# Fewer powers in a quantised stage, and its turns and second evacuation by channel halves

## What was changed

The first of the stage's two powers computes only the square root (two columns, not four); the inverse scale is now a reciprocal on DVE of the floored root. PE turns the scaled x and w channel half by channel half, waiting for one half at a time. After the rounding, ACT evacuates the turned w in two halves, and PE's products take the first halves of the channels for both outputs, then the second. The last sublayers and the second quantised product are as before.

```diff
-        ratio, root, ratio2, root2 = tile("ratio", 2, KD), tile("roots", 2, KD), tile("ratio2", 2), tile("roots2", 2)
+        ratio, root, ratio2, root2 = tile("ratio", KD), tile("roots", KD), tile("ratio2", 2), tile("roots2", 2)
...
@@ POOL
-            eng.tensor_tensor(root[:, :, :], ratio[:, :, :], nm.halves[:, :, :], ALU.pow).then_inc(root_r, 1)
+            eng.tensor_tensor(root[:, :], ratio[:, :], nm.halves[:, 0, :], ALU.pow).then_inc(root_r, 1)
...
@@ PE
             for bank, o, ready in ((XB, 0, xs_op), (WB, 1, ws_op)):
-                eng.wait_ge(ready, 2)
-                for r in range(2):
-                    for k in range(KD):
+                for k in range(KD):
+                    eng.wait_ge(ready, k + 1)
+                    for r in range(2):
                         mm = eng.transpose(bank[:, r * D + k * P:r * D + (k + 1) * P], OP[:, 2 * o + k, r * P:(r + 1) * P],
                                            nm.ident[:, :])
                 mm.then_inc(tp_r, 1)
...
             for bank, o in ((XB, 0), (WB, 1)):
                 eng.wait_ge(q2_r, o + 1)
-                for r in range(2):
-                    for k in range(KD):
+                for k in range(KD):
+                    for r in range(2):
                         mm = eng.transpose(bank[:, k * S + r * P:k * S + (r + 1) * P], Q2[:, 2 * o + r, k * P:(k + 1) * P],
                                            nm.ident[:, :])
-                mm.then_inc(tb_r, 1)
+                    if k == KD - 1 or bank is not XB:
+                        mm.then_inc(tb_r, 1)
...
             eng.wait_ge(qtx_r, 1)
-            eng.wait_ge(qtw_r, 1)
-            for o in range(2):
-                for k in range(KD):
+            for k in range(KD):
+                eng.wait_ge(qtw_r, k + 1)
+                for o in range(2):
                     mm = eng.matmul(GU[:, o * S:(o + 1) * S], QT[:, 2 + k, o * P:(o + 1) * P], QT[:, k, :],
-                                    start=(k == 0), stop=(k == KD - 1))
-            mm.then_inc(gu_r, 1)
+                                    start=(k == o == 0), stop=(k == KD - 1), skip_group_check=True)
+                    if k == KD - 1:
+                        mm.then_inc(gu_r, 1)
...
@@ ACT
-            eng.wait_ge(tb_r, 2)
-            eng.activation(QT[:, 2:4, :], rows(WB), ACT.Copy, bias=-MAGIC).then_inc(qtw_r, 1)
+            eng.wait_ge(tb_r, 1 + KD)
+            for k in range(KD):
+                eng.activation(QT[:, 2 + k, :], WB[:, k * S:(k + 1) * S], ACT.Copy, bias=-MAGIC).then_inc(qtw_r, 1)
...
@@ DVE
-            eng.scalar_tensor_tensor(ratio[:, :, :], am[:, None, :].to_broadcast((P, 2, KD)), EPS_Q,
-                                     nm.recip_w[:, None, 0:2].to_broadcast((P, 2, KD)), ALU.max, ALU.mult).then_inc(rt_r, 1)
+            eng.scalar_tensor_tensor(ratio[:, :], am[:, :], EPS_Q, nm.recip_w[:, 0:2], ALU.max, ALU.mult).then_inc(rt_r, 1)
...
-            eng.tensor_scalar(s1[:, :], root[:, 0, :], EPS_Q, None, ALU.max).then_inc(s_r, 1)
-            eng.tensor_scalar(rs1[:, :], root[:, 1, :], 1.0 / EPS_Q, None, ALU.min).then_inc(rs_r, 1)
+            eng.tensor_scalar(s1[:, :], root[:, :], EPS_Q, None, ALU.max).then_inc(s_r, 1)
+            eng.wait_ge(s_r, 1)
+            eng.reciprocal(rs1[:, :], s1[:, :]).then_inc(rs_r, 1)
...
-            eng.wait_ge(gu_r, 1)
+            eng.wait_ge(gu_r, 2)
```

## The program it belongs to

```python
def _smooth_quant_linear(x, w):
    amax_x = jnp.max(jnp.abs(x), axis=0)
    amax_w = jnp.max(jnp.abs(w), axis=0)
    s = jnp.sqrt(jnp.maximum(amax_x, EPS) / jnp.maximum(amax_w, EPS))
    s = jnp.maximum(s, EPS)
    xs = x / s
    ws = w * s
    x_scale = jnp.maximum(jnp.max(jnp.abs(xs), axis=-1, keepdims=True), EPS) / QMAX
    w_scale = jnp.maximum(jnp.max(jnp.abs(ws), axis=-1, keepdims=True), EPS) / QMAX
    x_q = jnp.clip(jnp.round(xs / x_scale), -QMAX, QMAX)
    w_q = jnp.clip(jnp.round(ws / w_scale), -QMAX, QMAX)
    return x_q @ w_q.T * x_scale * w_scale.T

h = _smooth_quant_linear(xe, guw)        # xe = layernorm(x), 256 x 256
gate, up = jnp.split(h, 2, axis=-1)
a = jax.nn.silu(gate) * up
x = x + _smooth_quant_linear(a, dw)
```

## Baseline

| what | before |
|---|---|
| time, median of 3 runs (lowest to highest) | 194.14 us (193.66 to 194.2) |
| time of the profiled execution | 193.61 us |
| its span, slowest core (all cores) | 191.8 us (191.2 to 191.8) |
| PE busy | 175.7 us (92%) |
| DVE busy | 151.2 us (79%) |
| ACT busy | 118.8 us (62%) |
| POOL busy | 65.4 us (34%) |
| chain that ended last | PE 57%, DVE 23%, ACT 9%, issue 5%, POOL 3%, DMA 2% |

### One profiled run, no edit

One profiled execution on the slowest core, in us unless ns is written; L12 is line 12 of the kernel. 1 busy time (PEld: TensorE's weight loads), 2 busy tenths in 40 slices (PEclk: granted clock), 3 DMA queues, 4 the chain that ended last, 5 costly groups with the idle time before them and its releaser, 6 DMA issues.

```text
span 191.8 us, 3692 instructions; the slowest of 8 cores (191.2 to 191.8 us)
## 1 busy us (share of the span) xinstructions
PE 175.7 (92%) x1315; PEld 154.8 (81%) x1315; DVE 151.2 (79%) x348; ACT 118.8 (62%) x257; POOL 65.4 (34%) x73
## 2 busy tenths in 40 slices
PE   7799999977879899999999799899999899999994
PEld 7588666557878799968846788899999698999993
DVE  1768579276868867987897999999999777999932
ACT  2464787993647635550478889997860069867330
POOL 4370356582210200003110299899996110000000
PEclk9999999999999999999999999999999999999999
DMA  5999999994000000000000500000444992000000
GB/s 149 245 322 331 330 319 333 341 334 182 2 0 3 0 0 0 3 0 0 2 0 5 181 38 2 3 2 0 100 149 125 309 289 102 0 3 0 0 0 27
DMA packets 5089, 20.31 MB, mean 106 GB/s; under 512 B 960, under 2 KB 1616, under 8 KB 3408
## 3 DMA queue, kind: packets, MB, share of 16 engines
q1 hardware_dynamic: 5072, 20.08, 33.0%
HBM read 19.94 MB, written 0.14 MB: 105 GB/s over the span
## 4 chain that ended last, share of the span: by engine, by line
PE 57%; DVE 23%; ACT 9%; issue 5%; POOL 3%; DMA 2%; DVEq 0%; POOLq 0%; ACTq 0%
PE m_y L1388 6%; PE m_u L1373 5%; ACT m_decay L1520 3%; DVE m_conv L1592 3%; PE a_m L438 2%; PE a_scoresT L426 2%; PE e_out L1759 2%; DVE s_won L1069 2%; DMA X<-in_x 2%; PE e_turned L1800 2%; PE e_out L1761 2%; PE e_out L1760 2%; PE s_gate_up L1016 2%; PE e_gate L1760 2%; PE e_gate L1761 2%
## 5 line engine op out<-in xcount | busy, mean ns | idle before, releaser
L1643 DVE TENSOR_TENSOR_SCAN m_h<-m_decay,m_u 128x256 f32<-128x256 f32 x64 | 37.7, 662 | 0.8 <-ACT m_decay L1520 0.5
L1520 ACT ACTIVATE m_decay<-m_deltaT,m_A 128x256 f32<-128x256 f32 x64 | 26.9, 498 | 1.5 <-DVE m_h L1643 1.4
L221 DVE TENSOR_TENSOR experts_low<-experts,experts_high 128x768 fp32r<-128x768 f32 (+1 forms) x26 | 22.7, 900 | 0.0
L214 ACT ACTIVATE experts_high<-experts 128x768 fp32r<-128x768 f32 (+1 forms) x30 | 22.0, 795 | 0.0
L1373 PE MATMUL m_u<-m_b_diag,m_dxT 128*128 128x256 f32 x128 | 19.7, 296 | 1.5 <-ACT m_deltaT L1547 0.8
L1281 POOL TENSOR_TENSOR m_h<-m_h,m_C 128x512 f32<-128x512 f32 x15 | 19.0, 1285 | 2.5 <-DVE m_h L1643 2.5
L1373 PEld LDWEIGHTS m_u<-m_b_diag,m_dxT 128*128 128x128 f32 x128 | 16.5, 190 | 2.4 <-ACT m_deltaT L1547 1.1
L1388 PE MATMUL m_y<-m_h,identity 128*128 128x128 f32 x128 | 16.5, 275 | 0.0
L1388 PEld LDWEIGHTS m_y<-m_h,identity 128*128 128x128 f32 x128 | 15.6, 192 | 0.1
L1907 DVE SCALAR_TENSOR_TENSOR e_act<-e_up,e_share,e_silu 128x96 f32<-128x96 f32 (+2 forms) x34 | 8.9, 318 | 4.1 <-ACT e_silu L1844 2.3
L622 ACT ACTIVATE a_probsT<-a_scoresT 128x512 f32<-128x512 f32 x16 | 8.7, 595 | 3.4 <-PE a_scoresT L426 3.3
(11 more groups left out here) (392 smaller groups left out, 501.8 us busy)
## 6 DMA issues: line engine op xcount, KB each, us to landing
experts<-in_experts SPq DMA_DIRECT2D x9, 1152.0 KB, 15.4
f_gate<-in_f_gate SPq DMA_DIRECT2D x1, 1024.0 KB, 10.2
f_up<-in_f_up SPq DMA_DIRECT2D x1, 1024.0 KB, 12.8
f_down<-in_f_down SPq DMA_DIRECT2D x1, 1024.0 KB, 14.8
m_C<-c_scratch SPq DMA_DIRECT2D x1, 1024.0 KB, 5.8
wq<-in_wq SPq DMA_DIRECT2D x2, 256.0 KB, 4.6
wk<-in_wk SPq DMA_DIRECT2D x2, 256.0 KB, 5.1
m_in<-in_m_in SPq DMA_DIRECT2D x1, 512.0 KB, 15.1
```

The costliest lines, as they stand in the source:

```text
L214: eng.activation(high[:, at], whole[:, at], ACT.Copy).then_inc(self.high_r, 1)
L221: eng.tensor_tensor(low[:, at], whole[:, at], high[:, at].bitcast(F32), ALU.subtract).then_inc({"dve": self.low_dve_r, "pool": self.low_po ...
L1520: op = eng.activation(dec[:, k % ND, n, :], delta[:, e, :], ACT.Exp, scale=A[:, at:at + 1])
L1643: op = eng.tensor_tensor_scan(hb[k % NB][:, n, :], dec[:, k % ND, n, :], ins[:, n, :], 0.0, ALU.mult, ALU.add)
```

## Measured

The kernel needs nearly the same time, 0.3% less.

| what | before | after |
|---|---|---|
| time, median | 194.0 us | 193.29 us |
| ratio of after to before, 95% interval | | 0.997 (0.996 to 0.998) |
| time of the profiled execution | 193.61 us | 193.29 us |
| span of the eight cores, mean | 191.56 us | 191.0 us |
| `q_ratio` to `q_y`, least and most of eight cores | 16.84 and 16.86 us | 16.22 and 16.24 us |

The medians are over all six executions of each kernel (the first three of before are the ones that the forecast started from), while the ratios, here and in the experiments, leave out slow executions such as the one of 206.08 us, without which the median before is 193.85 us. The kernel is faster by 0.3%, about 0.6 us. The last two rows are worked out from the timelines of all eight cores (start of one row less start of the other, and span less the start of `q_y`, the last step of the stage on DVE).

What follows compares the result with a forecast made beforehand. The prediction took one serial chain of small steps, with no engine full, to bound the kernel there. Roots 0.2, turns 0.2 and second evacuation 0.1 to 0.2 us sum to 0.5 to 0.6 off 194.14: 193.6 us, range 193.0 to 194.3.

Steps and rivals of the forecast that it cites:

- one serial chain: Where the change acts, small steps run DVE, POOL, DVE, PE, ACT, PE, DVE; gains reach the end nearly whole.
- the roots: First power of the stage: halving its four columns saves about 0.32 us, 0.10 to 0.13 comes back, net 0.2.
- the first turns: Turns of x on PE: two of four run under scaling of the second half, 0.44 us left, gain 0.2.
- the second evacuation: ACT's copy in two halves: only two of four products still follow, so 0.1 to 0.2 us is gained.
- serial reciprocal: Roots: maximum then reciprocal need about 0.40 us, against 0.30 for overlapping maximum and clamp; 0.10 to 0.13 comes back.
- The warm matmuls: On PE ahead of the turns of x: they end at about 46.8, just when the first half comes.
- the split of expert weights on DVE, the row broadcast on ACT: Beside the second evacuation: moves to just under the limit and may eat part of its 0.1 to 0.2 us.
- The extra cost of two copies: Second evacuation on ACT: two halves end about 0.05 us later than the one copy of 512 columns.
- the sum: Roots, turns and second evacuation together: a gain of 0.5 to 0.6 us, to 193.6 us, 0.3% under 194.14.
- the stretch behind the last copy: Second evacuation: two of the four products, which took 0.60 us in all, still follow; about 0.38 left.
- The feared ways to a slower time: Evacuations not overlapping on ACT, serial reciprocal, later transfers and splits falling badly: 194.8 us; chance of slower 0.09.

## Looking back

### Why the prediction was right, and where it was off

**The main cause.** The kernel became faster (0.997, interval 0.996 to 0.998) because three steps of one serial chain in the quantised stage became shorter: the roots by 0.18 us, the first turns by 0.22 and the second evacuation with its products by 0.21, 0.62 us together before rounding. From the stage's first ratio (`q_ratio`) to its last output (`q_y`) the cores took 16.85 us before and 16.23 after, each of the eight within 0.01 us of it, and the rest of the program behind the stage took 130.13 and 130.16 us.

**That the stage is one serial chain and that later stages hang on it whole.** Right. The strongest evidence is a delay: with the first power of the kernel before widened to eight columns, the stage became 0.64 us longer, the rest kept its length, and the time rose from 193.9 to 194.56 us (ratio 1.0041, interval 1.0028 to 1.0055). Removed and added lengths alike came through: over seven kernels the stage varied by 1.26 us and the mean of the rest by 0.11.

**The roots, forecast as 0.32 saved by the narrower power and 0.10 to 0.13 given back by the serial reciprocal, net 0.2.** Right to 0.02 us. With the roots changed alone the time went from 193.9 to 193.69 us (ratio 0.9988), and the step from the start of `q_ratio` to the start of DVE's `q_scaled` from 1.56 to 1.38. The power went from 1.02 to 0.70 us. From its end to the scaling went 0.44 us for 0.30, so 0.14 was given back, a little over the forecast: the reciprocal starts 0.20 after the maximum it reads, and the independent clamp of the kernel before started 0.08 after it.

**The first turns by channel halves, with two of the four under the scaling of the second half, forecast as 0.2.** Right: 0.22. With this alone the time was 193.69 us against 193.9 (ratio 0.9986), and the step from scaling to row maximum 1.41 us for 1.63. From the end of the second scaled half to the end of the turns the kernel after takes 0.49 us (47.25 to 47.74), near the 0.44 forecast for the two turns left. The warm matmuls ahead of the turns, forecast to end just when the first half comes, held nothing up: they ended 0.20 us ahead of the first turn with the turns alone changed and 0.01 in the kernel after, with the same step of 1.41.

**The second evacuation by halves, forecast as 0.1 to 0.2, with the split of expert weights on DVE and the row broadcast on ACT perhaps eating part.** The overlap was right, and the size a little low: the step from the start of ACT's evacuation of w to the start of `q_gate`, which reads the products, took 1.24 us for 1.46, a gain of 0.21, and with this alone the time was 193.76 us against 193.9 (ratio 0.9992, interval 0.9983 to 1.0). The extra cost of two copies, forecast as 0.05, was 0.06. What the sum had mis-sized is the stretch behind the last copy: it shrank from 0.74 to 0.47 us, by 0.27, where 0.22 was counted from the products alone. The first product used to start 0.14 after the whole copy. Now the third, the first that needs the last half, starts 0.09 after it and shows no wait for it, since the four products take 0.60 us in all as before; they simply start 0.21 us earlier. And nothing was eaten. The split ended 0.03 us behind the products, and with it moved away from the place ahead of `q_gate` the step was still 1.25 us; the row broadcast ended 0.31 us ahead of `q_gate`. The Trainium skill, "ScalarE: Activation LUTs", section "What ACT_TABLE_LOAD costs", puts an ACTIVATE with immediate scale and bias at 186 ns plus 0.833 ns per element, and says that such instructions back to back overlap by about 93 ns. The trace agrees closely: 0.38 us for 256 columns and 0.60 for 512 (399 and 613 ns, an estimate by the page), and an overlap of 0.10 in the pair of 0.66.

**The sum, 0.5 to 0.6 us, to 193.6 us, at the bound between a gain and none.** The sum was low by little (0.62 in the stage). The measured time, 193.29 us, is 0.3 below the forecast, though, and that is the starting point and not the gain: the forecast was taken off 194.14, the median of three executions, and the ratio is taken from 193.85, which is 0.29 lower. As a ratio, 0.9972 was forecast and 0.997 measured. The feared ways to a slower time did not occur: the two copies overlapped on ACT by 0.10 us, and the part behind the stage kept its length (130.13 and 130.16 us).

### What to carry to other kernels

In a stage of small dependent steps, count only the latency of the steps on the chain, pay for what a rewrite makes serial (a reciprocal behind its input), and price a halving by what it lets start earlier, not by how long the group of instructions looks. Where the consumer catches up and waits, as the turns did, count from the moment the last half is ready; where it never waits, as the products here, count from the first half. A chain of waits names whoever came last, even by 0.03 us; before calling such a neighbour the new limit, see whether the step keeps its length with the neighbour elsewhere. For parts worth 0.1% each, compare the same step on all eight cores, where it repeats to about 0.01 us, and use the timed runs for the sum.

### What the runs showed of the hardware that was not expected

- The stage's second power, over two columns, took 0.70 us in the six kernels where DVE was idle beside it, and 1.34 us, on each of the eight cores, where the expert split was moved beside it and DVE ran its 128x768 subtraction of two SBUF tiles (0.95 us, begun 0.16 us earlier). The power ended 0.55 us after the subtraction, less than the 0.70 it takes alone, so whether it stood still all the time is not shown. The first power, beside which DVE reduced a PSUM tile, kept its 0.70 (1.02 over four columns). The Trainium skill, "SBUF — State Buffer", section "Who interferes with whom", says that a DVE instruction with two SBUF inputs contends with a GpSimd instruction that reads SBUF, and that one with at most one SBUF input, outside the modes of DVE that use two ports, does not; both cases agree with the runs here. These numbers add that even a POOL instruction over two columns per partition was held up, by 0.64 us. This is one place in one kernel, and no other DVE instruction was put there.
- The power's time over its columns was 0.65 (1 column, in the layer norm), 0.70 (2), 1.02 (4) and 1.65 us (8): nearly flat up to two, then 0.16 per column.
